# Second attention: blocks in alternating order, score steps placed evenly in the issue order

**Profile.** One profiled execution on the slowest core, in us unless ns is written; L12 is line 12 of the kernel. 1 busy time (PEld: TensorE's weight loads), 2 busy tenths in 40 slices (PEclk: granted clock), 3 DMA queues, 4 the chain that ended last, 5 costly groups with the idle time before them and its releaser, 6 DMA issues. The chain is left out here.

```text
span 2881.3 us, 57343 instructions
## 1 busy us (share of the span) xinstructions
PE 2585.1 (90%) x20200; PEld 1653.1 (57%) x20200; DVE 2018.4 (70%) x3770; ACT 1555.6 (54%) x2791; POOL 1069.5 (37%) x1005
## 2 busy tenths in 40 slices
PE   6899999999999999999759999649898997899999
PEld 6577677777767777777535557512222223555555
DVE  5767788676777767778659996437777874655444
ACT  3466666666666666667626664304546665433322
POOL 1345555454554545556528885200001003310000
PEclk9999999999999999999969999857879888999999
DMA  2000000000000000000000000210000001432111
GB/s 103 10 2 7 12 7 11 8 11 2 7 11 7 11 8 2 12 7 11 11 29 16 17 14 1 77 44 1 16 8 23 1 1 34 136 91 63 56 63 52
DMA packets 32519, 72.28 MB, mean 25 GB/s; under 512 B 6304, under 2 KB 10528, under 8 KB 32224
## 3 DMA queue, kind: packets, MB, share of 16 engines
q1 hardware_dynamic: 32224, 68.45, 7.4%
HBM read 61.55 MB, written 6.68 MB: 24 GB/s over the span
## 5 line engine op out<-in xcount | busy, mean ns | idle before, releaser
L539 POOL TENSOR_TENSOR a_p_lo<-a_p,a_p_hi 128x512 f16<-128x512 f32 (+3 forms) x640 | 650.0, 1022 | 657.3 <-ACT a_p_hi L693 654.8
L768 DVE TENSOR_TENSOR a_s<-a_ps_s,a_neg_rows 128x512 f32<-128x512 f32 (+3 forms) x640 | 386.5, 605 | 150.9 <-PE a_ps_s L613 101.0
L692 ACT ACTIVATE a_p<-a_s 128x512 f32<-128x512 f32 (+3 forms) x640 | 359.8, 562 | 210.1 <-DVE a_s L768 209.3
L1634 DVE TENSOR_REDUCE a_partial<-a_ps_m 128x1 f32<-128x512 f32 (+3 forms) x640 | 349.0, 603 | 146.5 <-PE a_ps_m L1562 82.1
L1615 ACT ACTIVATE a_p<-a_ps_s 128x1024 f32<-128x1024 f32 (+3 forms) x320 | 268.1, 894 | 266.0 <-PE a_ps_s L1585 265.0
L626 PE MATMUL a_ps_z<-a_v_hi,a_p_hi 128*128 128x129 f16 x2176 | 398.6, 221 | 3.4 <-DVE a_zn L778 3.4
L628 PE MATMUL a_ps_z<-a_v_hi,a_p_lo 128*128 128x129 f16 x2176 | 397.3, 220 | 0.0
L627 PE MATMUL a_ps_z<-a_v_lo,a_p_hi 128*128 128x128 f16 x2176 | 396.7, 219 | 0.0
L742 DVE TENSOR_REDUCE a_partial<-a_ps_aux 128x1 f32<-128x512 f32 (+3 forms) x640 | 360.6, 600 | 0.0
L693 ACT ACTIVATE a_p_hi<-a_s 128x512 f16<-128x512 f32 (+3 forms) x640 | 353.9, 553 | 0.0
L1558 PE MATMUL a_ps_m<-a_k_stack,a_q_stack 48*128 48x512 f16 (+3 forms) x640 | 192.0, 415 | 63.6 <-DMA a_q_stack<-qk 35.1
(11 more groups left out here) (352 smaller groups left out, 6053.9 us busy)
## 6 DMA issues: line engine op xcount, KB each, us to landing
w_stage<-in_f_chunks SPq DMA_DIRECT2D x25, 384.0 KB, 3.6
f_cw<-cw SPq DMA_DIRECT2D x32, 256.0 KB, 3.2
wa_stage_odd<-in_w_odd SPq DMA_DIRECT2D x10, 640.0 KB, 3.9
w_stage<-in_f_experts SPq DMA_DIRECT2D x8, 512.0 KB, 3.5
f_cw<-cw SPq DMA_DIRECT2D x16, 224.0 KB, 3.0
wa_stage_even<-in_w_even SPq DMA_DIRECT2D x9, 384.0 KB, 3.0
set_wmod<-in_wmod SPq DMA_DIRECT2D x2, 1536.0 KB, 9.1
f_cw<-cw SPq DMA_DIRECT2D x16, 192.0 KB, 2.8
```

The costliest lines, as they stand in the source:

```text
L539: nc.gpsimd.tensor_tensor(p_lo[:, u % PR, c:QB], p32[:, u % EB, c:QB], p_hi[:, u % PR, c:QB], ALU.subtract).then_inc(p_lo_ready, 1)
L692: nc.scalar.activation(p32[:, u % EB, c:QB], s32[:, u % SR, c:QB], ACT.Exp, scale=scale)
L768: nc.vector.tensor_tensor(s32[:, u % SR, c:QB], ps_s[:, u % SB, c:QB], neg_rows[:, h % 2, qb * QB + c:(qb + 1) * QB], ALU.add).then_inc(s_ ...
L1634: nc.vector.tensor_reduce(partial[:, h % 2, h // 2, qt % TPB, kb:kb + 1], ps_m[:, place[step] % AB, 0:max_keys1(qt, kb)], AX_X, ALU.max).t ...
```

**Timings so far.**

| | before |
|---|---|
| median of the timed runs | 2891.03 us |
| the profiled execution's own time | 2882.98 us |
| its span | 2881.3 us |
| TensorE (PE) busy | 2585.1 us, 90% |
| VectorE (DVE) busy | 2018.4 us, 70% |
| ScalarE (ACT) busy | 1555.6 us, 54% |
| GpSimd (POOL) busy | 1069.5 us, 37% |
| mean granted TensorE clock | 0.935 of full speed |

**Computes.**

```python
def _L1_attn_ref(x, Wq, Wk, Wv, Wo, bo):
    ...
    scores = jnp.einsum('bhqd,bhkd->bhqk', q, k)
    scores = jnp.where(causal, scores, -jnp.inf)
    attn = jax.nn.softmax(scores * scale, axis=-1)
    ctx = jnp.einsum('bhqk,bhkd->bqhd', attn, v).reshape(b, s, D)
    return ctx @ Wo + bo
```

**Patch.** The order of the query blocks within a group was ascending in groups 0 to 2 and descending in group 3; now it is ascending in even groups and descending in odd ones. In the order list the assumed time of a maximum is shorter, the assumed natural time of a score step is a little shorter, and the score steps of a block are stretched evenly until the next block's maxima are ready, if that is longer than their natural time. PV steps follow their score steps by two, as before. No instruction is added or removed.

```diff
-BLOCKS1 = [(g, qb) for g in range(FOURS) for qb in (range(NB) if g < FOURS - 1 else reversed(range(NB)))]
+BLOCKS1 = [(g, qb) for g in range(FOURS) for qb in (range(NB) if g % 2 == 0 else reversed(range(NB)))]
...
             timed.append((vector - 1.0, item))
-            vector += (max_keys1(*item[3:]) + 120) / 960
+            vector += (max_keys1(*item[3:]) + 70) / 960
         timed += [(vector - 1.0, ("COMBINE", n)), (vector + row, ("MROW", n))]
         vector += 0.6
         ready.append(vector + chain)
-    for s, (n, g, qb, kt) in enumerate(STEPS1):
+
+    def natural(s):
+        return 2 * (2 * (QB - first_col(*STEPS1[s][2:])) + 100) / 1150
+
+    for n in range(len(BLOCKS1)):
+        steps = [s for s, step in enumerate(STEPS1) if step[0] == n]
         scalar = max(scalar, ready[n])
-        place.append(scalar)
-        timed.append((scalar, ("S", s)))
-        scalar += 2 * (2 * (QB - first_col(qb, kt)) + 200) / 1200
+        spread = (ready[n + 1] - scalar) / sum(map(natural, steps)) if n + 1 < len(BLOCKS1) else 1.0
+        for s in steps:
+            place.append(scalar)
+            timed.append((scalar, ("S", s)))
+            scalar += max(1.0, spread) * natural(s)
     place += [scalar + 2.0 * (i + 1) for i in range(PV_LAG1 + 1)]
```

**Forecast.** The prediction took VectorE's maxima, fed by TensorE, to bound the second attention: about 350 us of maxima plus 130 us of late TensorE make 480. Maxima at 436 us would take some 38 us off 2891, giving 2853 us, range 2822 to 2887.

**After the run.** New time over old: 1.0071, so slower.

The change makes the kernel slower. The median after is 2907.51 us (2900.93 to 2910.64, 8 runs), before 2885.35 us over the 8 runs made beside it (2875.78 to 2893.53); the ratio is 1.0071 with a 95% interval of 1.0056 to 1.0086, which is about 20 us. The two profiled executions, 2882.98 and 2910.17 us, stand 27 us apart, some 5 us more than the medians.

What follows compares the result with a forecast made beforehand.

Steps and rivals of the forecast that it cites:

- Where the bottleneck was put: Second attention: VectorE's maxima are the longest chain, 349.0 us busy and 146.5 us idle before them, all waiting for TensorE.
- The order of the blocks: Second attention: alternating rising and falling groups alone should be worth little, since falling group 3 already had the same gaps.
- The clock should stay at 1.00 in most long blocks: Second attention's long blocks: spread scores fill maxima-only stretches, keeping TensorE at full clock and VectorE at about 5 of 6 us.
- The gaps were taken for waste: Second attention: after maxima-only stretches, scores restart at clock 0.50; ten such restarts, each costing an estimated 4 to 8 us.
- the 44 us (480 - 436): Second attention's four groups: maxima expected to take 436 us in place of 480.
- The sum: Second attention: maxima take about 349/0.8 = 436 us in place of 480; some 38 us come off the kernel's 2891.
- about 5 of 6 us: Most long blocks of the second attention: VectorE's expected busy time when TensorE stays at clock 1.00.
- The other side: Second attention: thin scores never raise the clock, VectorE 4.1 of 6 us, maxima 510 us, kernel about 2920; slower: chance 0.10.

**Why the prediction was wrong.**

In this part a group of blocks is called rising when its blocks go from short to long, and falling when they go from long to short; a gap is a stretch in which TensorE computes only the maxima's matmuls.

**Where the bottleneck was put: right.** The prediction said that VectorE's maxima are the longest chain of the second attention and that all their waiting is for TensorE. VectorE's 349 us of maxima did not move, and the idle time before them, 142.8 of 146.5 us of it ended by TensorE, grew to 161.3 us.

**The order of the blocks: right.** It was held to be worth little by itself. With the alternating order alone, put on the kernel before, the time was 2893.65 us, a ratio of 1.0016 (1.0002 to 1.0030).

**"The clock should stay at 1.00 in most long blocks": this is the step that failed.** It held for the falling groups, whose mean clock was 0.94, with TensorE busy 102.5 us, where the old falling group had 0.88 and 108.2 us. In the rising groups the opposite happened. There a short block's scores are stretched over a longer block's maxima. In the first group the clock started low and this thin flow lifted it only late and in part; in the third it started at 1.00 and fell to 0.50 under the flow. The third group went from a mean of 0.88 to 0.73 and from 116.9 to 133.4 us, the first from 0.66 to 0.58 and from 116.3 to 122.3 us. The prediction generalized from windows with dense bursts at full clock; no row before showed what a steady, half-dense flow does.

**The gaps were taken for waste: a second step that failed.** The prediction saw the restarts at clock 0.50 that follow a gap, where VectorE gets 1.67 to 2.98 of 6 us, and counted each as a loss of 4 to 8 us to be won. It gave no price to what the gap earns. In the gaps of the kernel before, at the low clock, VectorE was busy 0.98 of the time; in the stretches with scores at full clock it was busy 0.79. Removing a gap removes the restart, but also a time in which the low clock costs the maxima almost nothing. Where the clock did rise the two nearly cancelled: with the stretching the falling groups took 119.1 and 119.2 us, without it, all else kept, 121.7 and 121.6. So of the 44 us (480 - 436) that the prediction expected from the four groups, the two in which the clock came near to what it said gave 5.0.

**The size.** The sum divided 349 us by 0.8, VectorE's share for the maxima over the whole stage; its "about 5 of 6 us" for the long blocks would be 0.83. The falling groups gave 90.64 us of 119.1, which is 0.76 or 4.6 of 6, and that with VectorE's other work in it. The range ended at 2887 us, the time is 2907.51 us.

**The other side was named, and it is what came, in part.** The strongest way to slower was that thinly spread scores no longer bring the clock up. For it the prediction had VectorE at 4.1 of 6 us; in the thin stretches at the low clock it was 0.68, which is 4.1 of 6. It put the maxima at 510 us over the whole stage and the kernel at about 2920; from the first maximum to the last they took 500 us, since only the rising groups fell into it. It had been given a chance of one in ten.

**The main cause of the measured outcome** is the stretching of the score steps. With the stretching alone taken out, and the new order and the new assumed times kept, the kernel took 2894.74 us, a ratio to before of 1.0008 (0.9996 to 1.0020), against 2907.51 us and 1.0071 with it. With the stretching kept and the old order of three rising groups put back it took 2922.39 us, 1.0114 (1.0093 to 1.0134). With the stretching more of the score and sum matmuls fall into time at half clock: 135 us of the stage were spent at the low clock with scores flowing, against 90 us before, while the time at the low clock with maxima alone fell from 60 to 24 us. The mean clock of the stage hardly changed, 0.79 against 0.81 from its first maximum to its last; what changed is which work falls into the low part.

That the time is lost to the clock and not to the fine mixing in the in-order list was read from the traces, not forced by a run. Inside the changed kernel the 64 maxima of a longest block took 48.8 us beside sixteen score steps at a mean clock near 0.9 and 54.8 us beside twelve near 0.67, and the sum matmuls of 512 columns lasted 637 ns in a mixed stretch at 1.00 and 1046 ns in one at 0.50. The run meant to force it, 192 extra matmuls in the rising groups, took 2942.57 us without lifting the clock, so it decides nothing on this point. Why the thin flow goes with the low clock is not shown.

The two levels fit the Trainium skill, "TensorE: Matmul & The Clock Gate", Part 1, which has a monitor set TensorE's clock to 1.2 or 2.4 GHz by how busy the engine has been: windows of 6 us stay at 0.50 or 1.00 for long stretches, and the values between are what a window that holds a change would average to. How busy the engine is in the profile does not tell the level here: TensorE was busy 4.86 of 6 us in a burst at 1.00, and in the run with extra matmuls 72 of 74 us at a mean clock of 0.55. There the measurement decides: busy time as the profile counts it did not lift the clock.

**What to carry to other kernels.**

Before evening out a bursty schedule on TensorE, ask what each phase does at half clock. A phase that another engine limits even at half clock may sit there almost for free, and dense bursts at full clock beside it can be the better pattern: the kernel with gaps and bursts took 2894.74 us, the evenly stretched one 2907.51. An even mixture that stays at the low clock, as in the rising groups here, pays half speed on everything. Look at the granted clock by kind of work, since a mean clock that hardly moves can hide this.

**What was not expected of the hardware.**

A TensorE that the profile shows as almost fully busy is not sure to be granted the full clock: busy 72.04 of 74 us at 0.55 with extra 128-row matmuls of 256 columns in it, and busy 5.77 of 6 us at 0.50 with thin scores, while a burst of scores and sums with 4.86 of 6 us busy ran at 1.00. In the line, the first figure behind the comma is TensorE's busy time, and the one behind the five engines is the clock:

```profile
2310.00:2316.00 6.00, 4.86 (x37) 1.10 (x40) 5.15 (x9) 4.02 (x5) 0.00 (x0) 1.00 0.00 0
```

The same matmuls last longer at the low clock (those of the sums 1046 ns at 0.50 and 637 ns at 1.00), so a low clock by itself raises the busy share, and the share can't be read as the cause of either level. What decides the level in the thin stretches stays open.
